# The self-attention loop of a decoder layer: stages of a unit moved to later units, and exponentials put first on ACT

## The chip, the cores and the metric

The kernel runs on one core of one Trainium2 chip. The metric is the time of one execution in device microseconds, taken as the median of several. A core has five engines with instruction queues of their own: PE (matmuls, and transposes done as matmuls), DVE, ACT, POOL, and SP, which issues the DMAs here. They meet only at semaphores, each engine works strictly in the order of its queue, and that order is written out by hand in this kernel.

## The reference

Two decoder layers with layer norms behind each block, on `x` of 2 x 256 rows of 512, with a context of 2 x 512 rows. The change lies in the second layer's self-attention and in the projection of the context's keys and values for the cross-attention that follows:

```python
# second layer, self-attention: 32 heads of 16, causal, with a bias linear in distance
qkv = hidden_states @ w_attn + b_attn
scores = einsum('bqhd,bkhd->bhqk', q, k) / 16 + slopes[:, None, None] * (key - query)   # keys <= query
out = einsum('bhqk,bkhd->bqhd', softmax(scores), v) @ w_proj + b_proj
...
# second layer, cross-attention: the part whose keys and values are made in the same loop
k = rmsnorm((ctx @ k_proj_w.T).reshape(B, 512, 8, 128));  v = (ctx @ v_proj_w.T).reshape(B, 512, 8, 128)
```

## The kernel before

The loop has 8 iterations `i` (`CT`), the first and the last unrolled. Iteration `i` does four heads of the self-attention for both batches and, with them, one tile of 128 context rows of the key and value projection. Its eight units `u` = 0 to 7 are one head of one batch each: `e = u // 4` says which stacked pair of heads, `hd` which of the pair, `b` the batch. A unit passes through these stages, named here as in the text below:

- S(u), on PE, L1714 and L1715: the scores of 256 queries, 128 and 256 columns, into bank 1 or 2 by the parity of `u`.
- M(u), on DVE, L1274: adds the bias, takes row maxima, writes `rowp[u % 2]`.
- E(u), on ACT, L796: two exponentials in place in `rowp`, with sums into `zsum`.
- parts(u), on DVE, L1236 and L1238 (`two_parts`): the probabilities as two 16-bit halves in `phl[u % 2]`.
- TP(u), on PE, L1684: six transposes into bank 3 or 4. out(u): the copy of that bank to `ptb[u % 2]`, on DVE for even `u` (L1243), on ACT for odd `u` (L784).
- PV(u), on PE, L1699: the products with the values, into bank 5. After four units DVE reduces the bank (`rows_sum`, L1248), scales by the sums (`rows_out`, L1255, L1257, L1260) and frees it.

Between them PE does the projection, 48 matmuls of 512 columns in an iteration, a quarter of a projection per unit: CH(u), L1548 to L1550. CH(0) to CH(3) make the keys' two halves in banks 6 and 7, CH(4) to CH(7) the values' halves in the same two banks. So CH(4) waits until DVE has scaled the first key half out of bank 6 (`key_rows(0)`, L1290), which needs ACT's squares (`key_square`, L803), DVE's sums (`key_sum`, L1281 and L1284) and POOL's power (`key_power`, L553). The scaled keys are transposed on PE (`transpose_keys`, L1740) through bank 0 and copied out on ACT (`keys_out`, L809). Bank 0 also carries the transposes of the stacked queries and keys of coming heads (L1674), which ACT copies out (`copy_stack`, L775, L778 and L779) and which POOL has stacked before (`stack_queries` and `stack_keys`, L531 to L544). POOL makes the biases too (`head_bias`, L560). Bank 0 is handed on by a count, `b0_full` and `b0_free`.

The order on the engines before: PE has TP(u-2), S(u), CH(u), PV(u-2), then a transpose into bank 0; DVE has parts(u-1), out(u-2), M(u), then the key work; ACT has out(u-2), E(u), then the rest. In the last iteration `keys_out(0)`, `values_out(0)`, `keys_out(1)` and `values_out(1)` all stand on ACT behind unit 7, and SP starts the loads for the next stage when the last projection matmul is done (`kv_done`, 4 * CT): the first query weights, `bpb` and the mask.

Of the kernel before, what the change touches and what calls it, by code (L numbers as in the profile page):

```python
# [41 lines left out]
def decoder_kernel(nc, x, ctx, ctxT, amask, w0T, m0T, qs, wfT, fbias, centT, asg,  # L42
                   waT, ba, wpT, bp, wqT, wkT, wvT, woT, nw, wbT, bb, raT, br, lb, const, out):
    with ExitStack() as st:
# [397 lines left out]
        def _(pool):  # L442
# [121 lines left out]
            def pool_body(i, odd, last=False):  # L564
                head_bias(i * 4 + 2, 0)
                if not last:
                    pool.wait_ge(b0_full, i * 6 + 4)
                    stack_queries(i * 2 + 2)
                key_power(i, 0)
                if not last:  # L570
                    stack_keys(i * 2 + 2)
                head_bias(i * 4 + 3, 1)
                if not last:
                    context_low(i + 1, 1 - odd)
                key_power(i, 1)
                if not last:
                    head_bias(i * 4 + 4, 0)
                    pool.wait_ge(b0_full, i * 6 + 7)
                    stack(i * 2 + 3)
                    head_bias(i * 4 + 5, 1)  # L580
# [101 lines left out]
        def _(act):  # L682
# [103 lines left out]
            def act_body(i, odd, first=False, last=False):  # L786
# [18 lines left out]
                def keys_out(h):  # L805
                    act.wait_ge(b0_full, i * 6 + (5 if h == 0 else 6 if last else 8))
                    if last:
                        act.wait_ge(kv_done, 4 * CT)
# [11 lines left out]
                for u in range(8):  # L820
                    if u % 2 and u > 1:
                        transposed_out(i, u - 2)
                    elif u == 1 and not first:
                        transposed_out(i - 1, 7)
# [5 lines left out]
                    if u in (1, 3):  # L830
                        key_square(u // 2)
                    if u == 3 and not last:
                        context_high(i + 1, 1 - odd, first)
                    if u == 4 and not last:
                        keys_out(0)
                    if u == 5 and not last:
                        copy_stack(i * 6 + 5, 0, 0)
                    if u == 5 and not last:
                        values_out(0)
                    if u == 6 and not last:  # L840
                        copy_stack(i * 6 + 6, 1, 0)
# [160 lines left out]
        def _(dve):  # L1002
# [262 lines left out]
            def dve_body(i, first=False):  # L1265
                def maxima(u):

                    dve.wait_ge(sc_done, i * 8 + u + 1)
                    if u % 2 == 0:
                        dve.wait_ge(bias_ready, i * 4 + u // 2 + 1)  # L1270
                    dve.sem_inc(dve_passed, 1)
# [14 lines left out]
                def key_rows(h):  # L1286
                    dve.wait_ge(k_power, i * 2 + h + 1)
                    if h or not first:
                        dve.wait_ge(b0_full, i * 6 + (5 if h else 2))
# [5 lines left out]
                for u in range(8):  # L1295
                    if u == 6:
                        rows_sum(i, 0)
                    if u == 2 and not first:
# [9 lines left out]
                    maxima(u)  # L1308
                    if u in (2, 4):
                        key_sum(u // 2 - 1)  # L1310
                    if u == 6:
                        rows_out(i, 0)
                    if u == 2 and not first:
# [8 lines left out]
            dve_body(CT - 1)  # L1322
# [216 lines left out]
        def _(pe):  # L1539
# [165 lines left out]
            def pe_body(i, odd, first=False, last=False):  # L1705
# [30 lines left out]
                def transpose_keys(h):  # L1736
                    pe.wait_ge(k_row, i * 2 + h + 1)
                    pe.wait_ge(b0_free, i * 6 + (4 if h == 0 else 5 if last else 7))
# [4 lines left out]
                for u in range(8):  # L1743
                    if u >= 2:
# [15 lines left out]
                    if u == 7:  # L1760
                        transpose_keys(1)

# [7 lines left out]
            for u in (6, 7):  # L1770
                transpose_probs(CT - 1, u)
            for u in (6, 7):
                probs_values(CT - 1, u)
# [258 lines left out]
```

## Time and profile before

| what | value |
|---|---|
| median of 3 executions | 841.37 us (841.03 to 841.69) |
| the profiled execution | 842.45 us, span 840.6 us |
| the loop, from its first transpose to the first of the stage behind it | 135.16 to 327.25 us, 192.09 us |
| busy in that stretch | PE 176.13, DVE 155.27, ACT 144.77, POOL 97.42 us |
| TensorE's granted clock in that stretch | 0.97 of full speed |

The profiled execution is 1.08 us above the median, and its own time is 1.85 us above its span. A busy engine in these views is one with an instruction in its pipeline, so PE's busy time overlaps itself: a matmul of 512 columns shows 0.39 us and the next one starts 0.23 us after it. Where a duration is wanted, the time from one start to the next is used.

### The profile page before, as it was taken

The numbers are of one execution on the slowest core, as the hardware profiler recorded it, in microseconds if no ns is written. First come the engines' busy times: TensorE is split into PE (matmuls) and PEld (weight loads), VectorE is DVE, ScalarE is ACT, GpSimd is POOL, SyncE is SP. The second block draws the span as 40 slices with busy tenths as digits, with TensorE's granted clock in tenths as the row PEclk, the third lists the DMA queues.
The fourth block names the chain that finished last, engine by engine and source line by source line (L and its number), as shares of the span: only waits on it lengthen the run. The fifth ranks groups of instructions, "written<-read, shape, count | busy, mean of one in ns | idle before, by whom it ended". The sixth has DMA issues, their size and how long they took to land.

```text
span 840.6 us, 14998 instructions
## 1 busy us (share of the span) xinstructions
PE 745.4 (89%) x4637; PEld 621.3 (74%) x4639; DVE 648.6 (77%) x1662; ACT 474.6 (56%) x1081; POOL 343.9 (41%) x332
## 2 busy tenths in 40 slices
PE   4629597999999997779999999999999999999876
PEld 3318486777777775557888888888888888887765
DVE  5987733888888884767887978878789788788665
ACT  2332143877877874357657656666666665666410
POOL 1559255555544542543334422434144332423231
PEclk9868698999999998899999999999999999999988
DMA  8602110000000012102011101110111101020001
GB/s 308 233 9 92 59 54 0 14 14 14 2 11 12 12 51 88 50 1 65 36 51 51 39 12 50 50 50 0 50 50 50 50 0 50 0 100 27 13 1 50
DMA packets 21828, 39.36 MB, mean 47 GB/s; under 512 B 1760, under 2 KB 6368, under 8 KB 21792
## 3 DMA queue, kind: packets, MB, share of 16 engines
q1 hardware_dynamic: 21792, 38.91, 13.4%
q8 instruction: 19, 0.31, 0.1%
q14 instruction: 17, 0.14, 0.1%
HBM read 37.86 MB, written 1.05 MB: 46 GB/s over the span
## 4 chain that ended last, share of the span: by engine, by line
PE 64%; DVE 16%; ACT 7%; issue 6%; POOL 1%; DVEq 0%; POOLq 0%; ACTq 0%
PE bank L1548 17%; PE bank L1550 16%; PE bank L1549 16%; PE bank L1846 6%; DVE ptl L1388 2%; PE bank L1674 2%; ACT rowp L796 1%; PE bank L1684 1%; DVE rowp L1274 1%; ACT wqh L870 1%; PE bank L1817 1%; PE bank L1699 1%; DVE px L1373 1%; ACT px L908 1%; PE bank L1740 1%
## 5 line engine op out<-in xcount | busy, mean ns | idle before, releaser
L908 ACT ACTIVATE px<-px,small 128x512 f32<-128x512 f32 x128 | 91.5, 716 | 122.0 <-DVE small L1373 122.0
L614 POOL TENSOR_TENSOR wol<-stg,woh 128x512 fp32r<-128x512 f32 x32 | 40.5, 1294 | 117.9 <-ACT woh L876 117.9
L1388 DVE TENSOR_TENSOR ptl<-bank,pth 128x512 fp32r<-128x512 f32 x128 | 82.2, 683 | 8.1 <-ACT pth L914 7.0
L1373 DVE CUSTOM_DVE_ANT_0 px<-bank,mk 128x512 f32<-128x512 f32 x128 | 82.7, 682 | 0.9 <-PE bank L1550 0.9
L629 POOL TENSOR_TENSOR small<-small,half 128x4 f32<-128x4 f32 x32 | 36.1, 1128 | 110.7 <-DVE small L1353 110.6
L1548 PE MATMUL bank<-ptl,vh 128*128 128x256 f32 x256 | 74.8, 292 | 3.8 <-issue 1.9
L796 ACT ACTIVATE rowp<-rowp,nrm 128x128 f32<-128x128 f32 (+1 forms) x128 | 57.1, 447 | 34.7 <-DVE nrm L1274 33.9
L1549 PE MATMUL bank<-pth,vl 128*128 128x256 f32 x256 | 72.2, 282 | 0.0
L1550 PE MATMUL bank<-pth,vh 128*128 128x256 f32 x256 | 72.2, 282 | 0.0
L1846 PE MATMUL bank<-cst,px 128*128 128x128 f32 x512 | 70.1, 277 | 2.3 <-DVE px L1382 2.2
L914 ACT ACTIVATE pth<-bank 128x512 fp32r<-128x512 f32 x128 | 69.5, 597 | 2.3 <-PE bank L1846 1.4
L1382 DVE TENSOR_SCALAR px<-px,small 128x512 f32<-128x512 f32 x128 | 62.7, 490 | 4.5
L1846 PEld LDWEIGHTS bank<-cst,px 128*128 128x128 f32 x512 | 57.3, 142 | 6.9 <-DVE px L1382 4.3
L1393 DVE TENSOR_TENSOR otl<-bank,oth 128x256 fp32r<-128x256 f32 x64 | 27.0, 421 | 41.4 <-ACT oth L919 41.0
L1548 PE MATMUL bank<-kl,qth 128*128 128x512 f32 x128 | 56.2, 439 | 0.0
L1548 PEld LDWEIGHTS bank<-ptl,vh 128*128 128x128 f32 x256 | 48.6, 190 | 7.5 <-issue 6.3
L1548 PE MATMUL bank<-wql,xth 128*128 128x512 f32 x128 | 51.9, 405 | 2.4 <-ACT yb L893 1.7
L603 POOL TENSOR_TENSOR wql<-stg,wqh 128x512 fp32r<-128x512 f32 x32 | 43.8, 1402 | 22.2 <-ACT wqh L870 22.2
L1548 PE MATMUL bank<-wol,oth 128*128 128x512 f32 x128 | 50.4, 394 | 1.6 <-DVE xr L1398 1.6
L1549 PE MATMUL bank<-wqh,xtl 128*128 128x512 f32 x128 | 51.3, 400 | 0.0
L1550 PE MATMUL bank<-wqh,xth 128*128 128x512 f32 x128 | 51.1, 399 | 0.0
L1550 PE MATMUL bank<-kh,qth 128*128 128x512 f32 x128 | 50.7, 396 | 0.0
(281 smaller groups left out, 2276.0 us busy)
## 6 DMA issues: line engine op xcount, KB each, us to landing
stg<-in_wqT SPq DMA_DIRECT2D x8, 1024.0 KB, 5.5
stg<-in_woT SPq DMA_DIRECT2D x8, 1024.0 KB, 5.0
waraw<-in_waT SPq DMA_DIRECT2D x1, 3072.0 KB, 15.6
ctxn<-in_ctx SPq DMA_DIRECT2D x2, 1024.0 KB, 14.4
ctr<-in_ctxT SPq DMA_DIRECT2D x8, 256.0 KB, 2.6
wkraw<-in_wkT SPq DMA_DIRECT2D x1, 2048.0 KB, 7.9
wvraw<-in_wvT SPq DMA_DIRECT2D x1, 2048.0 KB, 7.8
m<-in_m0T SPq DMA_DIRECT2D x1, 1024.0 KB, 5.6
```

The costliest lines, as they stand in the source:

```text
L603: pool.tensor_tensor(wql[:, c, :], stg[:, c, :], wqh[:, c, :].bitcast(F32), ALU.subtract)\
L614: pool.tensor_tensor(wol[:, j, :], stg[:, j, :], woh[:, j, :].bitcast(F32), ALU.subtract)\
L796: act.activation(r, r, ACT.Exp, scale=-1.0, bias=nrm[:, 2 * (u % 2) + q:2 * (u % 2) + q + 1], accum_out=zsum[:, z:z + 1]).then_inc(ex_done, 1)
L908: act.activation(px[k][:], px[k][:], ACT.Exp, scale=-1.0, bias=xmx[:, k:k + 1], accum_out=xz[:, k:k + 1]).then_inc(s_exp, 1)
L914: act.activation(pth[:, :, q * P:(q + 1) * P], bank[2 + q][:].rearrange("p (k q) -> p k q", q=P), ACT.Copy).then_inc(p_high, 1)
L1373: dve.tensor_tensor_reduce(px[k][:], bank[at_bank + q][:], mk[:, q, :], -1.0, 3e38, ALU.add, ALU.min, xmx[:, k:k + 1]).then_inc(s_max, 1)
L1382: dve.tensor_scalar(px[k][:], px[k][:], xzi[:, k:k + 1], None, ALU.mult).then_inc(p_norm, 1)
L1388: dve.tensor_tensor(ptl[:, :, cols], bank[2 + q][:].rearrange("p (k q) -> p k q", q=P), pth[:, :, cols].bitcast(F32), ALU.subtract).then_i ...
L1548: pe.matmul(into, lh, rl, start=first, stop=False)
L1549: pe.matmul(into, ll, rh, start=False, stop=False)
L1550: return pe.matmul(into, lh, rh, start=False, stop=last)
L1846: ins = pe.transpose(bank[2 + q][:, n * P:(n + 1) * P], px[k][:, n * P:(n + 1) * P], ident)
```

## The change

Nothing is added or left out in what is computed; the counts that the semaphores wait for are adapted to the new order. On PE a unit is now S(u), TP(u-2), the transpose into bank 0, CH(u), PV(u-3): the value products come a unit later, and the bank-0 transposes stand ahead of the projection. On DVE it is M(u), then `rows_sum`, parts(u-1), out(u-2), the key work: the maxima of a unit come ahead of the parts of the last one. `rows_sum` and `rows_out` move from units 2 and 6 to units 3 and 7. On ACT E(u) comes first, then the copies out of bank 0, then out(u-2); the squares move from units 1 and 3 to 2 and 4, the transposes of the stacked queries and of `transpose_keys(0)` change places.

```diff
@@ pool_body
                 if not last:
-                    pool.wait_ge(b0_full, i * 6 + 4)
+                    pool.wait_ge(b0_full, i * 6 + 3)
                     stack_queries(i * 2 + 2)
                 key_power(i, 0)
                 if not last:
+                    pool.wait_ge(b0_full, i * 6 + 4)
                     stack_keys(i * 2 + 2)
...
                     head_bias(i * 4 + 4, 0)
+                    pool.wait_ge(b0_full, i * 6 + 5)
+                    stack_queries(i * 2 + 3)
                     pool.wait_ge(b0_full, i * 6 + 7)
-                    stack(i * 2 + 3)
+                    stack_keys(i * 2 + 3)
@@ act_body
                 for u in range(8):
-                    if u % 2 and u > 1:
-                        transposed_out(i, u - 2)
-                    elif u == 1 and not first:
-                        transposed_out(i - 1, 7)
                     exponentials(u)
...
-                    if u in (1, 3):
-                        key_square(u // 2)
+                    if u in (2, 4):
+                        key_square(u // 2 - 1)
+                    if u == 4 and not last:
+                        copy_stack(i * 6 + 4, 0, 0)
+                    if u == 5 and not last:
+                        keys_out(0)
+                    if u == 6 and not last:
+                        copy_stack(i * 6 + 6, 1, 0)
+                    if u % 2 and u > 1:
+                        transposed_out(i, u - 2)
+                    elif u == 1 and not first:
+                        transposed_out(i - 1, 7)
@@ dve_body
                         dve.wait_ge(bias_ready, i * 4 + u // 2 + 1)
+                    if not (first and u < 2):
+                        dve.wait_ge(phl_ready, i * 8 + (u - 1))
...
                 for u in range(8):
-                    if u == 6:
+                    maxima(u)
+                    if u == 7:
                         rows_sum(i, 0)
-                    if u == 2 and not first:
+                    if u == 3 and not first:
                         rows_sum(i - 1, 1)
...
-                    maxima(u)
                     if u in (2, 4):
                         key_sum(u // 2 - 1)
-                    if u == 6:
+                    if u == 7:
                         rows_out(i, 0)
@@ pe_body
                 for u in range(8):
+                    scores(u)
                     if u >= 2:
                         transpose_probs(i, u - 2)
                     elif not first:
                         transpose_probs(i - 1, u + 6)
-                    scores(u)
-                    context_half(u // 2, (2, 3) if u % 2 else (0, 1))
-                    if u >= 2:
-                        probs_values(i, u - 2)
-                    elif not first:
-                        probs_values(i - 1, u + 6)
                     if u < 2:
                         transpose_stack(i * 2 + 1, i * 6 + 2 + u, u)
-                    if u == 4:
+                    if u == 5:
                         transpose_keys(0)
-                    if u in (5, 6) and not last:
-                        transpose_stack(i * 2 + 2, i * 6 + u, u - 5)
+                    if u in (4, 6) and not last:
+                        transpose_stack(i * 2 + 2, i * 6 + u, u // 2 - 2)
                     if u == 7:
                         transpose_keys(1)
+                    context_half(u // 2, (2, 3) if u % 2 else (0, 1))
+                    if u >= 3:
+                        probs_values(i, u - 3)
+                    elif not first:
+                        probs_values(i - 1, u + 5)
```

The order of DVE in units 2 and 3, taken from the unrolled last iteration, where no register instruction stands between. Before, from the sum of the first key half in unit 2 to its scaling in unit 3 (the four L1274 rows are M(3)):

```order
L1281 TENSOR_REDUCE nrm<-yb 128x4
L1284 TENSOR_SCALAR nrm<-nrm 128x4
L1255 TENSOR_SCALAR nrm<-nrm 128x8
L1257 RECIPROCAL nrm<-nrm 128x8
L1260 TENSOR_TENSOR ao<-orow,nrm 128x4x32
L1236 TENSOR_SCALAR phl<-rowp 128x384
L1238 SCALAR_TENSOR_TENSOR phl<-rowp,phl 128x384
L1274 ISA rowp,nrm<-bank,bias 128x128
L1274 ISA nrm 128x1
L1274 ISA rowp,nrm<-bank,bias 128x256
L1274 ISA nrm 128x1
L1290 TENSOR_TENSOR yb<-bank,nrm 128x512
```

Now, from behind the same sum (in the changed file the lines up to `rows_out` are three lower, those behind it five; the four L1279 rows are M(3), L1251 is `rows_sum`, L1239 and L1241 are parts(2)):

```order
L1279 ISA rowp,nrm<-bank,bias 128x128
L1279 ISA nrm 128x1
L1279 ISA rowp,nrm<-bank,bias 128x256
L1279 ISA nrm 128x1
L1251 TENSOR_REDUCE orow<-bank 128x128
L1239 TENSOR_SCALAR phl<-rowp 128x384
L1241 SCALAR_TENSOR_TENSOR phl<-rowp,phl 128x384
L1258 TENSOR_SCALAR nrm<-nrm 128x8
L1260 RECIPROCAL nrm<-nrm 128x8
L1263 TENSOR_TENSOR ao<-orow,nrm 128x4x32
L1295 TENSOR_TENSOR yb<-bank,nrm 128x512
```

M(3) moved ahead of `rows_sum`, parts(2) and `rows_out`, which now all stand between the maxima and the scaling of the keys, and `rows_sum` came from unit 2.

The end of the loop on PE, unit 7 of the last iteration and what follows it. Before (L1714 and L1715 are S(7), L1548 to L1550 CH(7), L1740 the second transpose of keys, the 12 of L1684 TP(6) and TP(7)):

```order
L1714 MATMUL bank<-kzb_120,qt_117 128x128
L1715 MATMUL bank<-kzb_120,qt_117 128x256
L1548 MATMUL bank<-wvl,cth_110 128x512
L1549 MATMUL bank<-wvh,ctl_106 128x512
L1550 MATMUL bank<-wvh,cth_110 128x512
L1548 MATMUL bank<-wvl,cth_110 128x512
L1549 MATMUL bank<-wvh,ctl_106 128x512
L1550 MATMUL bank<-wvh,cth_110 128x512
L1699 MATMUL bank<-v_100,ptb 128x48 x6
L1740 MATMUL bank<-cst,yb 128x128 x4
L1684 MATMUL bank<-idh,phl 128x128 x12
L1699 MATMUL bank<-v_100,ptb 128x48 x12
```

Now (L1719 and L1720 are S(7), L1689 TP(5) and then TP(6), L1745 the transpose of keys):

```order
L1719 MATMUL bank<-kzb_120,qt_117 128x128
L1720 MATMUL bank<-kzb_120,qt_117 128x256
L1689 MATMUL bank<-idh,phl 128x128 x6
L1745 MATMUL bank<-cst,yb 128x128 x4
L1553 MATMUL bank<-wvl,cth_110 128x512
L1554 MATMUL bank<-wvh,ctl_106 128x512
L1555 MATMUL bank<-wvh,cth_110 128x512
L1553 MATMUL bank<-wvl,cth_110 128x512
L1554 MATMUL bank<-wvh,ctl_106 128x512
L1555 MATMUL bank<-wvh,cth_110 128x512
L1704 MATMUL bank<-v_100,ptb 128x48 x6
L1689 MATMUL bank<-idh,phl 128x128 x6
```

The second transpose of keys, which waits for `keys_out(0)` on ACT, moved from behind CH(7) to ahead of it.

## Rows read from the trace of the kernel before

**Rows 1.** PE in order of time: start us, us, engine, line, operation, shapes, idle before.
```profile
146.18 0.30 PE L1714 MATMUL bank<-kzb,qt 128*128 128x128 f32 x1
...
168.43 0.31 PE L1714 MATMUL bank<-kzb,qt 128*128 128x128 f32 x1
...
213.94 0.31 PE L1714 MATMUL bank<-kzb,qt 128*128 128x128 f32 x1
...
216.12 0.31 PE L1714 MATMUL bank<-kzb,qt 128*128 128x128 f32 x1
...
218.58 0.51 PE L1684 MATMUL bank<-idh,phl 128*128 128x128 f16 x6 [0.46 <-DVE phl L1238]
...
219.74 0.50 PE L1548 MATMUL bank<-wvl,cth 128*128 128x512 f32 x1 [0.35 <-DVE yb L1290]
...
222.54 0.31 PE L1714 MATMUL bank<-kza,qt 128*128 128x128 f32 x1
...
225.20 0.31 PE L1714 MATMUL bank<-kzb,qt 128*128 128x128 f32 x1
...
304.39 0.31 PE L1714 MATMUL bank<-kzb,qt 128*128 128x128 f32 x1
```

**Rows 2.** DVE in order of time, units 2 and 3 of iteration 3.
```profile
213.35 0.56 DVE L1248 TENSOR_REDUCE orow<-bank 128x128 f32<-128x384 f32 x1 [0.40 <-PE bank L1699]
...
217.75 0.78 DVE L1238 SCALAR_TENSOR_TENSOR phl<-rowp,phl 128x384 f16<-128x384 f32 x1
218.45 0.28 DVE L1274 CUSTOM_DVE_ANT_0 rowp<-bank,bias 128x128 f32<-128x128 f32 x1
...
219.00 0.68 DVE L1290 TENSOR_TENSOR yb<-bank,nrm 128x512 f32<-128x512 f32 x1
```

**Rows 3.** ACT in order of time, iterations 2 and 3.
```profile
205.54 0.59 ACT L779 ACTIVATE kzb<-bank 64x512 fp32r<-64x512 f32 x1
206.16 0.81 ACT L784 ACTIVATE ptb<-bank 128x768 f16<-128x768 f16 x1
...
219.66 0.58 ACT L803 ACTIVATE yb<-bank 128x512 f32<-128x512 f32 x1
```

**Rows 4.** POOL in order of time, units 2 and 3 of iteration 3.
```profile
216.75 1.01 POOL L553 TENSOR_TENSOR nrm<-nrm,half 128x4 f32<-128x4 f32 x1 [1.29 <-DVE nrm L1284]
217.72 0.40 POOL L541 CAST sk<-kr 128x256 fp32r x1
218.30 0.81 POOL L544 TENSOR_TENSOR sk<-kr,sk 128x256 fp32r<-128x256 f32 x1 [0.19 <-POOL sk L541]
219.25 0.83 POOL L560 TENSOR_TENSOR bias<-cst 128x384 f32<-128x384 f32 x1
```

**Rows 5.** DVE lines: operations, count, least/median/greatest ns, first and last start.
```profile
L1238 DVE SCALAR_TENSOR_TENSOR phl<-rowp,phl x64: 557/559/1616, 141.7 to 321.5; 128x384 f16<-128x384 f32 x64
...
L1353 DVE TENSOR_SCALAR small<-small x32: 170/170/291, 356.9 to 742.9; 128x4 f32<-128x4 f32 x32
```

**Rows 6.** POOL and DVE in order of time, behind the loop.
```profile
355.89 1.29 POOL L624 TENSOR_TENSOR vl<-vf,vh 128x512 fp32r<-128x512 f32 x1
...
356.92 0.29 DVE L1353 TENSOR_SCALAR small<-small 128x4 f32<-128x4 f32 x1
```

**Rows 7.** The end of the loop: PE, SP and DVE in order of time.
```profile
322.27 1.01 PE L1740 MATMUL bank<-cst,yb 128*128 128x128 f32 x4 [1.86 <-ACT kf L809]
...
325.46 0.42 PE L1699 MATMUL bank<-v,ptb 128*128 128x48 bf16 x6 [0.47 <-ACT ptb L784]
...
320.41 0.51 SPq L408 DMA_DIRECT2D bpb<-in_bp  x1
...
328.64 1.29 DVE L1331 TENSOR_TENSOR atl<-bank,ath 128x512 fp32r<-128x512 f32 x2 [1.45 <-ACT ath L863]
```

**Rows 8.** Stretch at the end: busy of each engine, granted clock, DMA share, GB/s.
```profile
322.00:324.00 2.00, 1.73 (x13) 1.70 (x14) 0.06 (x2) 1.29 (x4) 1.15 (x1) 0.59 0.95 341
```

**Rows 9.** DMA issue: KB, median us from issue to landing.
```profile
bpb<-in_bp SPq DMA_DIRECT2D x1, 256.0 KB, 5.8
```

More of the change, by code:

```diff
@@ L805, in keys_out @@
                 def keys_out(h):
-                    act.wait_ge(b0_full, i * 6 + (5 if h == 0 else 6 if last else 8))
-                    if last:
+                    act.wait_ge(b0_full, i * 6 + ((5 if last else 6) if h == 0 else 6 if last else 8))
+                    if last and h:
                         act.wait_ge(kv_done, 4 * CT)
@@ L829, in act_body @@
                         copy_stack(i * 6 + 3, 1, 1)
-                    if u in (1, 3):
-                        key_square(u // 2)
+                    if u in (2, 4):
[10 more added lines that the diff above has]
+                        transposed_out(i - 1, 7)
                     if u == 3 and not last:
                         context_high(i + 1, 1 - odd, first)
[L834 to L838, printed above, removed]
+                    if u == 6 and not last:
                         values_out(0)
-                    if u == 6 and not last:
-                        copy_stack(i * 6 + 6, 1, 0)
                     if u >= 4 and last:
@@ L1263, in rows_out, with dve_body @@
                                   ALU.mult).then_inc(o_out, 1)
-            def dve_body(i, first=False):
+            def dve_body(i, first=False, last=False):
                 def maxima(u):
@@ L1288, in key_rows @@
                     if h or not first:
-                        dve.wait_ge(b0_full, i * 6 + (5 if h else 2))
+                        dve.wait_ge(b0_full, i * 6 + ((5 if last else 6) if h else 2))
                     dve.tensor_tensor(yb[:, 0, :].rearrange("p (g d) -> p g d", d=HD),
@@ L1307, in dve_body @@
                         transposed_out(i - 1, 6)
-                    maxima(u)
                     if u in (2, 4):
                         key_sum(u // 2 - 1)
-                    if u == 6:
+                    if u == 7:
                         rows_out(i, 0)
-                    if u == 2 and not first:
+                    if u == 3 and not first:
                         rows_out(i - 1, 1)
@@ L1321, in _ @@
                 dve_body(j * 2 + 2)
-            dve_body(CT - 1)
+            dve_body(CT - 1, last=True)
             two_parts(CT - 1, 7)
@@ L1737, in transpose_keys @@
                     pe.wait_ge(k_row, i * 2 + h + 1)
-                    pe.wait_ge(b0_free, i * 6 + (4 if h == 0 else 5 if last else 7))
+                    pe.wait_ge(b0_free, i * 6 + ((4 if last else 5) if h == 0 else 5 if last else 7))
                     for g in range(4):
@@ L1769, in _ @@
             pe_body(CT - 1, 1, last=True)
[L1770 to L1773, printed above, removed]
+            transpose_probs(CT - 1, 6)
+            probs_values(CT - 1, 5)
+            transpose_probs(CT - 1, 7)
+            probs_values(CT - 1, 6)
+            probs_values(CT - 1, 7)
             def transpose_ao(t):
```

## Prediction

> **What bounds the loop now.** I read the loop's stretch first (the table above), then PE in order of time, to see where it stands still, then DVE, ACT and POOL around those places. PE is the busiest engine, but it does not run through. In the starts of S(2) over the iterations [rows 1] the reader is to see the period: 168.43 to 304.39 us in six iterations, 22.66 us each. A unit that runs freely takes 2.18 us (S(2) to S(3), 213.94 to 216.12), one with a transpose into bank 0 takes 2.66 (222.54 to 225.20), so such a transpose is 0.48. Two units of the first kind and six of the second make 20.32 us of work. The other 2.34 us are waits. Two of them can be read directly: 0.46 before TP(2), for parts(2), and 0.35 before CH(4), for `key_rows(0)` [rows 1]; the rest lies in units 4, 7 and 0, at copies that ACT and DVE bring late. So the loop is limited by the ping-pong between engines, and up to 2.3 us an iteration could be had.
>
> **What the change removes.** DVE no longer waits for E(u) before it can take the next maxima, and PV has a unit more until its copy must be there. I cost the waits in units 7 and 0 at nothing in the new order; the unit of slack hides them.
>
> **What it adds.** CH(4) still waits for `key_rows(0)`, and that has moved. In the old order DVE goes from `rows_sum` at 213.35 to the end of `key_rows(0)`, and CH(4) starts at 219.74 [rows 1, 2]: 6.39 us, in which DVE does `rows_sum`, parts(1), out(0), M(2), `key_sum`, `rows_out`, parts(2), M(3), `key_rows` and waits for no other engine after its first start. The new order has exactly these nine pieces between S(2) and CH(4), but begins with M(2), so none of them can start ahead of S(2). Before, they began 0.59 us ahead of it.
>
> The new stretch from S(2) to CH(4):
> - S(2) until DVE has it: 0.50, an estimate. TP(2) and S(4) together last from 218.58 to 219.39, the end of PE's work ahead of its 0.35 wait [rows 1], and S is the larger part.
> - the nine pieces, 6.39 less 0.22: parts(2) there took 0.78 for L1238 where the median is 0.56 [rows 2, 5], which comes back below at its new place. 6.17.
> - `key_sum` waits a little for ACT: M to the end of the square is 1.79 us (218.45 to 220.24) [rows 2, 3], but E(2) now stands behind two key copies and out(7), 0.62 from start to start and 0.81, of which some 0.1 lies beside the next operation [rows 3]. These end 1.21 + 1.24 + 0.71 = 3.16 us after M(1), half a microsecond behind M(2), where E takes up its input 0.3 behind M. 0.15, an estimate.
> - the collision of DVE with POOL: 0.80, worked out next.
>
> Sum 7.62. PE has 5.47 us to do in this stretch: 219.74 less 213.94 less the two waits is 4.99, and the transpose of stacked queries, 0.48, now stands ahead of CH(4). So PE waits 2.15 us at CH(4), in place of 2.34 us in several places. An iteration is 20.32 + 2.15 = 22.47 us, 0.19 less than now; six of them give 1.1 us.
>
> **The collision.** When POOL's cast ran from 217.72 to 218.12 [rows 4], L1238 started at 217.75 and ended 0.41 behind the cast, its own 0.56 later than a start 0.15 ahead of the cast's end [rows 2, 5]: one waits until the other lets go. That holds for small operations too: L1353 on 4 columns takes 0.17, and took 0.29 when it met POOL's L624, ending 0.03 behind it [rows 5, 6]. Power, which reads only 4 columns, starts right behind `key_sum`; the cast follows 0.97 later, the subtraction 0.58 after that, then the bias [rows 4]. In the old order M(3) and `key_rows`, which read a bank, lay beside them. In the new order M(3), 0.55, and `rows_sum`, about 0.5, pass first, and then parts(2) and `rows_out` meet cast, subtraction and bias one after another: L1238 loses 0.1, L1255 about 0.5 behind the subtraction of 0.81, L1260 about 0.2 behind the bias of 0.83. At least 0.1 of this is sure from the L1238 row; the most is the whole of subtraction and bias, 1.6. I take 0.80, since L1255 is the same kind of operation as L1353.
>
> The Trainium skill, page "SBUF — State Buffer", section "Who interferes with whom", says that a VectorE instruction in a two-port mode, or with two inputs in SBUF, shares a port with GpSimd, and that the one that comes second is blocked for the whole of the other's instruction. The trace agrees, with 0.78 us for 0.56 and 0.29 for 0.17. By that rule `rows_out` is blocked and the stretch is 7.62 us; if only L1238 were, it would be 6.9.
>
> **The first iteration** has no `rows_sum` and no `rows_out` of an earlier one. The stretch is 7.62 - 0.5 - 0.8 - 0.7 - 0.15, 5.5 us, no longer than PE's own 5.47. From S(2) to the next S(2) I take 20.3 and 0.4 for the copies that ACT and POOL then bring late, 20.75, against 22.25 now (146.18 to 168.43) [rows 1]: 1.5 us gained. Bounds: 1.9, and 0.8 if PE waits for POOL's first stacks, whose transposes now stand ahead of CH(0).
>
> **The end of the loop** loses. Here `keys_out(0)` stands on ACT behind E(7), out(5) and the last weight copy. PE waited 1.86 us for it, until 322.27 [rows 7], with CH(7) already done. Now the transpose of keys stands ahead of CH(7), so CH(7) is done after the wait. I put the transpose 18.1 us behind the last S(2) (bounds 17.4, if POOL's weight subtractions do not meet DVE's parts(5), and 19.3 if they do so twice); it is 322.27 - 304.39 = 17.88 now [rows 1, 7]. From there to PV(7) it is 3.19 us now (325.46) [rows 7]. In the new order: the transpose 0.5, CH(7) 1.4 (a unit's 2.18 less 0.8 for S, TP and PV), and behind CH(7) on ACT `keys_out(1)`, `values_out(1)` and out(7), two copies of about 0.6 and one of 0.81 [rows 3] with their hand-overs, about 2.2: 4.1 us at the 2.4 GHz level. After the 1.86 us of standing still the granted clock was 0.59 in the two microseconds from 322 [rows 8], that is mostly the 1.2 GHz level. PE will stand still longer, some 3 us, so part of this is at half speed: with all of PE's share doubled it would be 6.0 us. I take 5.5. The end costs 0.2 + 2.3 = 2.5 us.
>
> SP issues the next stage's loads behind the last projection matmul. `bpb` was issued at 320.41 and landed 5.8 us later [rows 7, 9], 2.4 us ahead of L1331, at 328.64, which waits for it [rows 7]. The last projection matmul moves some 5 us behind, L1331 only 2.5, so that slack is used up: 0 to 0.7 us, I take 0.4.
>
> **Sum** against the profiled execution's 842.45 us: - 1.5 - 1.1 + 2.5 + 0.4 = + 0.3, 842.8 us. The median of the runs is 1.08 us lower, so it becomes 841.7 us: no change.
>
> **Rivals.**
> - The port is not contested, because POOL's work falls elsewhere. The stretch is 6.82, the iteration 21.67, six of them gain 5.9 in place of 1.1: 836.9 us. For it: POOL's order moves too. Against: power is released by `key_sum` and DVE's pieces follow the same sum, so the two keep step. 0.18.
> - The change does what its words say: CH(4) finds its bank free and PE runs through at 20.32 us. 6 x 2.34 = 14.0 gained instead of 1.1: 828.8 us. Against it speaks 6.17 us of DVE work, with no wait in it, beside 5.47 of PE's. 0.06.
> - Slower, by the end alone: parts(5) and the weight subtractions collide twice, as L1238's greatest 1616 ns [rows 5] shows can happen, the transpose comes 19.3 behind S(2), and all of CH(7) runs at 1.2 GHz. That is 1.2 + 0.5 more, and the later loads another 0.5: 843.9 us. It decides once the transpose comes later than 18.9. 0.19.
> - Slower, by bank 0: copies of ACT, which stand behind exponentials now, hand bank 0 on late, 0.3 us an iteration in units 5 to 0: 843.5 us. Against it: ACT is busy in 144.77 of the loop's 192.09 us (the table above). 0.11.
> - The forecast: 0.46.
>
> **Numbers.** What a measurement of this kernel can tell from no change is about 0.2%, 1.7 us: 839.7 to 843.0. Faster takes the first two rivals and a little of the forecast's own spread, 0.25; slower the next two, 0.29; no change 0.46. The range reaches to the first rival and beyond the third, where both slow ones meet, 836.9 to 845.7; the forecast's own is 839.5 to 843.5.
>
> **What would show it.** The starts of S(2) lie 22.3 to 22.6 us apart; PE has one long wait an iteration, 1.5 to 2.5 us ahead of CH(4), released by DVE's L1295, and none for `ptb`. On DVE parts no longer waits for ACT. L1258 and L1263 (`rows_out`) are longer than 0.17 and 0.29. In the last iteration PE waits some 3 us ahead of L1745, and CH(7) behind it is partly at half speed; the first `atl` (L1331 before) is released by the `bpb` transfer. The prediction is wrong if the wait at CH(4) is under 1 us, or if ACT's copies hold bank 0 in every iteration.

## The result, and the profile after

The changed kernel is slower: 865.74 us median (862.36 to 867.40) against 841.53, now of four executions. The estimated ratio is 1.0264, with a 95% interval of 1.0225 to 1.0303; the quotient of the two medians, 1.0288, lies inside it. The forecast was 841.7, its range ended at 845.7. The profiled execution took 864.86 us, with a span of 863.0. The difference of the spans, 22.4 us, by stretches (the starts of the same instructions in both traces):

| stretch | before | after | forecast |
|---|---|---|---|
| start to the first S(2) | 146.18 | 148.28 | same |
| first S(2) to S(2) | 22.25 | 21.34 | 20.75 |
| one of the next six iterations, mean | 22.66 | 25.25 | 22.47 |
| last S(2) to PV(7) | 21.07 | 24.73 | 23.6 |
| PV(7) to the first `atl` | 3.18 | 3.53 | 3.6 |
| first `atl` to the end of the span | 511.96 | 513.61 | same |

The six iterations bring 15.5 us of it. The first and the last stretch, 2.1 and 1.65 us, hold the same instructions in both kernels, save for the order of units 0 and 1, and they are not put down to the change: over all runs below the first takes 145.9 to 150.0 us and the last 509.6 to 514.2, and in e2 and e5, which are the changed kernel up to there, the first takes 146.3 and 146.2. First PE in order of time, the rows that answer to [rows 1] (columns as there):

```profile
148.28 0.22 PE L1719 MATMUL bank<-kzb,qt 128*128 128x128 f32 x1
...
169.62 0.31 PE L1719 MATMUL bank<-kzb,qt 128*128 128x128 f32 x1
...
220.22 0.31 PE L1719 MATMUL bank<-kzb,qt 128*128 128x128 f32 x1
...
222.50 0.31 PE L1719 MATMUL bank<-kzb,qt 128*128 128x128 f32 x1
...
225.26 0.34 PE L1704 MATMUL bank<-v,ptb 128*128 x6 [0.51 <-DVE orow L1251]
...
226.61 0.51 PE L1689 MATMUL bank<-idh,phl 128*128 128x128 f16 x6 [0.54 <-DVE phl L1241]
...
229.26 0.79 PE L1553 MATMUL bank<-wvl,cth 128*128 128x512 f32 x1 [1.70 <-DVE yb L1295]
229.85 0.63 PE L1554 MATMUL bank<-wvh,ctl 128*128 128x512 f32 x1
...
231.99 0.46 PE L1704 MATMUL bank<-v,ptb 128*128 x6
...
321.13 0.31 PE L1719 MATMUL bank<-kzb,qt 128*128 128x128 f32 x1
```

The long wait ahead of CH(4) is where the forecast put it, and `key_rows(0)` (now L1295) ends it. But from S(2) at 220.22 to CH(4) at 229.26 it is 9.04 us, not 7.62, with two more waits on the way, for `rows_sum` and for parts(2); it is 9.04 or 9.05 in all six iterations. And CH(4) then takes 2.73 us (229.26 to 231.99), each matmul 0.63 long where it was 0.39. The stretch on DVE and POOL, answering to [rows 2] and [rows 4], one fence per engine:

```profile
221.01 0.29 DVE L1279 CUSTOM_DVE_ANT_0 rowp<-bank,bias 128x128 f32<-128x128 f32 x1 [0.83 <-PE bank L1720]
...
224.93 0.51 DVE L1239 TENSOR_SCALAR phl<-rowp 128x384 f16<-128x384 f32 x1
225.47 1.09 DVE L1241 SCALAR_TENSOR_TENSOR phl<-rowp,phl 128x384 f16<-128x384 f32 x1
226.48 0.79 DVE L1258 TENSOR_SCALAR nrm<-nrm 128x8 f32<-128x8 f32 x1
...
227.67 0.94 DVE L1263 TENSOR_TENSOR ao<-orow,nrm 128x128 f32 x1 [0.17 <-DVE nrm L1260]
228.53 0.68 DVE L1295 TENSOR_TENSOR yb<-bank,nrm 128x512 f32<-128x512 f32 x1
```
```profile
223.86 1.01 POOL L553 TENSOR_TENSOR nrm<-nrm,half 128x4 f32<-128x4 f32 x1 [2.50 <-DVE nrm L1289]
224.82 0.40 POOL L541 CAST sk<-kr 128x256 fp32r x1
225.41 0.73 POOL L544 TENSOR_TENSOR sk<-kr,sk 128x256 fp32r<-128x256 f32 x1 [0.19 <-POOL sk L541]
226.10 1.14 POOL L560 TENSOR_TENSOR bias<-cst 128x384 f32<-128x384 f32 x1
227.20 1.26 POOL L477 TENSOR_TENSOR ctl<-ctr,cth 128x512 fp32r<-128x512 f32 x1
```

Read the two side by side: the cast meets L1239, the subtraction L1241, the bias L1258, and `context_low` L1263. The four take 0.51, 1.09, 0.79 and 0.94 us, where alone they take 0.35, 0.56, 0.16 and 0.29 (the first experiment's rows): 1.97 us lost. Then the granted clock (busy time of PE, its weight loads, DVE, ACT, POOL, then the clock, DMA share, GB/s), around CH(4) of iterations 3 and 4:

```profile
222.00:229.00 7.00, 4.52 (x41) 3.10 (x39) 6.62 (x15) 3.01 (x9) 4.41 (x5) 1.00 0.00 0
229.00:232.00 3.00, 2.73 (x7) 1.83 (x7) 2.82 (x10) 1.95 (x6) 0.03 (x1) 0.55 0.00 0
...
248.00:257.00 9.00, 6.29 (x54) 4.50 (x52) 8.53 (x23) 4.59 (x15) 4.41 (x5) 1.00 0.00 0
```

Behind the wait the clock is mostly at its 1.2 GHz level in iteration 3, and stays at 2.4 in iteration 4 behind the same wait. S(4) to S(5), which holds CH(4), is 6.63, 5.35, 6.69, 5.30, 6.31 and 5.36 us in the six iterations. Last the end of the loop, answering to [rows 7]:

```profile
339.83 0.67 ACT L812 ACTIVATE kf<-bank,nrm 128x512 f32<-128x512 f32 x1
...
340.64 0.63 PE L1745 MATMUL bank<-cst,yb 128*128 128x128 f32 x4 [3.06 <-ACT kf L812]
...
342.11 0.63 PE L1554 MATMUL bank<-wvh,ctl 128*128 128x512 f32 x1
...
345.86 0.32 PE L1704 MATMUL bank<-v,ptb 128*128 128x48 bf16 x6 [0.66 <-ACT ptb L787]
...
343.62 0.51 SPq L408 DMA_DIRECT2D bpb<-in_bp  x1
...
349.39 1.29 DVE L1336 TENSOR_TENSOR atl<-bank,ath 128x512 fp32r<-128x512 f32 x2 [1.91 <-DMA bpb<-in_bp]
```

PE waits 3.06 us for the transpose of keys, part of CH(7) behind it runs at half speed, and the first `atl` waits for `bpb`. Three of the four executions of one later run, e4, took 871 us at a lower granted clock than its fourth, 857.36 us, so its time is not compared.

### The profile page after: what moved, and what is told of

It is laid out like the page before. It is cut to its first block, busy times and chain, and to the rows that moved or that the text cites. A ratio compares the mean times of both kernels' runs of the same rounds, so it can differ in the third digit from the quotient of the medians.

```text
span 863.0 us, 15024 instructions
## 1 busy us (share of the span) xinstructions
PE 759.4 (88%) x4639; PEld 628.8 (73%) x4639; DVE 663.2 (77%) x1662; ACT 471.1 (55%) x1081; POOL 345.7 (40%) x332
## 4 chain that ended last, share of the span: by engine, by line
PE 63%; DVE 18%; issue 7%; ACT 4%; POOL 2%; DMA 1%; DVEq 0%; POOLq 0%; ACTq 0%; SPq 0%
PE bank L1553 17%; PE bank L1555 16%; PE bank L1554 16%; PE bank L1852 6%; DVE ptl L1393 2%; PE bank L1679 1%; PE bank L1689 1%; DVE phl L1241 1%; DVE phl L1239 1%; ACT wqh L873 1%; PE bank L1823 1%; DVE rowp L1279 1%; ACT px L911 1%; DVE px L1378 1%; PE bank L1720 1%
## 5 line engine op out<-in xcount | busy, mean ns | idle before, releaser
L1279 DVE CUSTOM_DVE_ANT_0 rowp<-bank,bias 128x128 f32<-128x128 f32 (+1 forms) x128 | 40.6, 354 | 28.8 <-PE bank L1720 24.3
```

The lines of the kernel that those rows point to most:

```text
L1279: dve.tensor_tensor_reduce(rowp[:, u % 2, cols], bank[1 + u % 2][:, cols], bias[:, u // 2 % 2, cols], -1.0, 3e38, ALU.add, ALU.min, nrm[:, ...
```

## The experiments

Theory P: DVE's operations collide with POOL's. Theory K: the stand-still at CH(4) costs a second time through the clock. Theory C: the chain behind S(2) is too long even alone. Theory T: the end. The kernel before was timed with each series; its median was 842.5 to 846.4 us, so ratios are compared. Period and stretch are means of six iterations in the profiled execution.

| run | us | ratio to before (95%) | period | S(2) to CH(4) | last S(2) to PV(7) |
|---|---|---|---|---|---|
| kernel before | 841.53 to 846.37 | 1 | 22.66 | 5.80 | 21.07 |
| changed kernel | 865.74 | 1.0264 (1.0225 to 1.0303) | 25.25 | 9.04 | 24.73 |
| e1 POOL late | 852.76 | 1.0121 (1.0056 to 1.0185) | 23.24 | 7.10 | 23.53 |
| e2 keys first | 854.19 | 1.0133 (1.0068 to 1.0198) | 24.11 | 7.10 | 24.58 |
| e3 DVE's old order | 881.68 | 1.0443 (1.0380 to 1.0507) | 27.49 | 8.13 | 26.89 |
| e4 end | 871.00 | not compared | 26.91 | 9.04 | 21.09 |
| e5 filler | 860.80 | 1.0177 (1.0116 to 1.0239) | 24.71 | 9.06 | 25.86 |
| e6 chain start | 867.75 | 1.0240 (1.0197 to 1.0283) | 26.22 | 8.93 | 23.39 |
| e7 three | 845.22 | 1.0008 (0.9984 to 1.0032) | 23.15 | 7.01 | 20.49 |
| e8 four | 848.24 | 1.0031 (1.0007 to 1.0055) | 23.71 | 6.34 | 20.35 |
| e9 light, changed | 846.50 | 1.0018 (0.9984 to 1.0053) | 22.24 | 7.12 | 23.27 |
| e10 light, before | 837.37 | 0.9911 (0.9879 to 0.9943) | 22.00 | 5.54 | 20.44 |
| e11 gated, changed | 841.42 | 0.9964 (0.9947 to 0.9982) | 22.72 | 7.18 | 20.61 |
| e12 gated, before | 840.84 | 0.9950 (0.9922 to 0.9978) | 22.17 | 5.53 | 21.10 |
| e13 light chain | 839.98 | 0.9950 (0.9928 to 0.9972) | 21.53 | 6.41 | 23.65 |
| e14 gated chain | 837.50 | 0.9920 (0.9888 to 0.9951) | 21.95 | 6.40 | 20.02 |
| e15 gated chain, keys | 839.04 | 0.9940 (0.9915 to 0.9966) | 22.15 | 5.73 | 19.87 |

**e1: POOL's stacks behind `key_rows(0)`.**
```diff
@@ pool_body
                     pool.wait_ge(b0_full, i * 6 + 4)
+                    pool.wait_ge(k_row, i * 2 + 1)
                     stack_keys(i * 2 + 2)
```


> Edit: POOL waits for key_rows(0) before it stacks the keys, so that stack_keys, the bias and context_low leave the stretch from S(2) to CH(4). Theory P (the two-port collision with POOL is what the stretch lost beyond the forecast): S(2) to CH(4) falls from 9.0 us to about 7.4, which is what it takes in the last iteration, where POOL does none of the three; 1.65 us in each of six iterations, about 10 us, and up to 4 more if CH(4) then never runs at half speed: 852 to 856 us. Theory C (the nine DVE pieces in a row are too long whatever POOL does): under 2 us gained, 864 us, because POOL's work meets the next parts instead.

The stretch fell to 7.07 to 7.14 us, the period by 2.0, and none of these six CH(4) ran at half speed (the 0.60 us that this gives back is part of the 2.0). DVE in the same place (lines are one higher here):

```profile
221.82 0.35 DVE L1240 TENSOR_SCALAR phl<-rowp 128x384 f16<-128x384 f32 x1
222.20 0.56 DVE L1242 SCALAR_TENSOR_TENSOR phl<-rowp,phl 128x384 f16<-128x384 f32 x1
222.68 0.16 DVE L1259 TENSOR_SCALAR nrm<-nrm 128x8 f32<-128x8 f32 x1
...
223.25 0.29 DVE L1264 TENSOR_TENSOR ao<-orow,nrm 128x128 f32 x1 [0.17 <-DVE nrm L1261]
223.46 0.68 DVE L1296 TENSOR_TENSOR yb<-bank,nrm 128x512 f32<-128x512 f32 x1
```

All four have their short durations again, and the stretch lost 1.90 to 1.97 us, theory P's sum. POOL's work now meets parts(3) (L1242 1.10) and later ones, so the period is still 0.6 above that of before. Over six iterations L1242 takes 0.76 us in the mean here and 0.77 in the changed kernel, so parts lose nearly as much as there: what a collision costs depends on what waits behind it.

**e2: `key_rows` ahead of `rows_out` on DVE.**
```diff
@@ dve_body
+                    if u in (3, 5):
+                        key_rows(u // 2 - 1)
                     if u == 7:
                         rows_out(i, 0)
                     if u == 3 and not first:
                         rows_out(i - 1, 1)
-                    if u in (3, 5):
-                        key_rows(u // 2 - 1)
```

> Edit: on DVE key_rows stands ahead of rows_out in unit 3, nothing else. Theory C (what matters is what stands between S(2) and key_rows(0) on DVE): rows_out, 2.0 us with its two blocked operations (0.79, 0.20, 0.94 and a gap), leaves the stretch; S(2) to CH(4) 9.0 -> 7.1 us, about 11 us gained, more if CH(4) then keeps the 2.4 GHz level: 850 to 855 us. Rival (DVE as a whole is the bound, so that M(4) behind comes as late as before): under 2 us gained, 864 us, with the wait moved from CH(4) to TP(3) or S(5)'s unit.

As theory C expected, 7.10 us. But the last operation of `rows_out` is blocked as before (L1263, 0.96 us; L1258 takes 0.19, as the bias now runs beside `key_rows`, which reads a bank) and makes M(4) and what follows late: S(5) to S(6) is 3.97 us in place of 2.66. Of the 1.94 us gained in the stretch and some 0.6 of clock at CH(4), 1.14 stay in the period.

**e3: DVE's old order with the new PE and ACT.**
```diff
@@ dve_body
-                    maxima(u)
                     if u == 7:
                         rows_sum(i, 0)
...
                         transposed_out(i - 1, 6)
+                    maxima(u)
```


> Edit: DVE goes back to parts(u-1), out(u-2), M(u) in each unit; rows_sum and rows_out stay in units 3 and 7, PE and ACT keep their new order. If the maxima put first on DVE are the cause (parts(1) can again begin ahead of S(2)): the loop's period falls from 25.25 us to 22.7 or less, and only the end of the loop stays slow: 845 to 850 us. Rival (PE's or ACT's new order is the cause): the period stays above 24.5 us and the time above 860 us.

The rival's bounds hold, and it is the slowest run of all, slower than with DVE's new order, so that order isn't by itself the cause. The stretch is 0.9 us shorter than in the changed kernel. The loss lies in unit 5: S(5) to S(6) is 3.9 to 6.5 us in place of 2.66. There PE waits for bank 0, and CH(5) behind the wait runs at half speed in four of the six iterations:

```profile
240.60 1.11 PE L1745 MATMUL bank<-cst,yb 128*128 128x128 f32 x4 [2.07 <-ACT qt L778]
```

L778, ACT's copy of the stacked queries out of bank 0, stands behind E(4) and the second square, and E(4) waits for M(4), which on DVE stands behind parts(3) and out(2) again. It is the mechanism of the prediction's rival on bank 0, in another order than the one it was named for. The new orders of DVE and ACT belong together.

**e4: the end as before**: in the last iteration `transpose_keys(1)` stands behind CH(7) and PV(4).
```diff
@@ pe_body
-                    if u == 7:
+                    if u == 7 and not last:
                         transpose_keys(1)
...
+                    if u == 7 and last:
+                        transpose_keys(1)
```


> Edit: in the last iteration alone transpose_keys(1) stands behind CH(7) and PV(4) again. Theory T (the end costs what CH(7) loses behind the wait for keys_out(0)): from the last S(2) to PV(7) 24.7 us becomes about 22.7, 2 us gained: 863.7 us. Rival (the end is late because the copies on ACT are, whatever PE does in between): under 0.7 us gained.

The end went from 24.73 to 21.09 us: from the transpose to PV(7) 5.22 became 2.71, which is theory T, and the transpose itself came 1.13 earlier, because here CH(4) of the last iteration ran at full clock. The pair e9 and e11, with the changed and the old end, shows the same: 5.39 and 2.70 us behind transposes that come 17.88 and 17.91 behind S(2). In the trace of e4 S(4) to S(5) is 6.6 to 6.7 us in all six iterations, behind the same 1.70 us wait, and the clock is at half for some 6 us from a CH(4) on:

```profile
206.00:209.00 3.00, 3.00 (x13) 2.09 (x13) 2.46 (x9) 1.95 (x6) 0.40 (x1) 0.50 0.00 0
209.00:212.00 3.00, 3.00 (x18) 2.71 (x16) 1.97 (x6) 1.64 (x6) 1.87 (x3) 0.51 0.01 3
```

**e5: more work for PE inside the wait.**
```diff
-                for t in range(T):
+                for t in list(range(T)) * times:
                     ins = pe.transpose(bank[0][:, t * P:(t + 1) * P], src[:, t, :], ident)
...
-                        transpose_stack(i * 2 + 2, i * 6 + u, u // 2 - 2)
+                        transpose_stack(i * 2 + 2, i * 6 + u, u // 2 - 2, 5 if u == 4 else 1)
```


> Edit: the four transposes of stacked queries that stand ahead of CH(4) are done five times over (same data, same place in bank 0): 1.44 us more work for PE in each of seven iterations, inside its wait for key_rows(0); nothing else. Theory K (the stand-still ahead of CH(4) sometimes lowers the granted clock, and CH(4) then runs at the 1.2 GHz level): S(2) to CH(4) stays 9.04 us, no CH(4) runs at half speed any more, S(4) to S(5) is 5.3 us in every iteration in place of 5.3 and 6.3 to 6.7: 3 to 4 us faster than the changed kernel, 860 to 863 us, and its runs lie closer together. Rival (the clock has other causes): half of the CH(4) still run at 0.43 us a matmul, the time stays at 865 to 867 us or above.

```profile
225.62 2.35 PE L1679 MATMUL bank<-cst,sq 128*128 128x128 f32 x20
227.94 0.50 PE L1553 MATMUL bank<-wvl,cth 128*128 128x512 f32 x1
228.28 0.39 PE L1554 MATMUL bank<-wvh,ctl 128*128 128x512 f32 x1
```

Twenty transposes in place of four, CH(4) no later behind S(2) (9.06), its matmuls 0.39 us long, and S(4) to S(5) 5.35 to 5.37 us in all six iterations. The period fell by 0.54 us, as theory K says. The first iteration, which has no such wait, pays 1.6, and the end, where the edit adds nothing, took 25.86 in place of 24.73, with all of CH(7) at half speed. The times don't lie closer together (855.9 to 866.5), and the intervals of this ratio and the changed kernel's overlap, so it is the trace that shows this. The Trainium skill, page "TensorE: Matmul & The Clock Gate", section "HAM oscillation — how this bites in real kernels", describes a wait that comes back in every pass and lets each pass start at the lower clock; three of the six iterations of the changed kernel agree, with 2.73, 2.73 and 2.35 us against 1.50 for CH(4), and the other three don't.

**e6: the chain starts earlier**: in unit 2 parts(1) ahead of M(2), the square ahead of E(2).
```diff
@@ dve_body
+                    if u == 2:
+                        two_parts(i, 1)
                     maxima(u)
...
-                    if u:
+                    if u and u != 2:
                         two_parts(i, u - 1)
@@ act_body
+                    if u == 2:
+                        key_square(0)
                     exponentials(u)
...
-                    if u in (2, 4):
-                        key_square(u // 2 - 1)
+                    if u == 4:
+                        key_square(1)
```


> Edit: in unit 2 alone DVE does parts(1) ahead of M(2) again, where it stands still for 0.83 us, and ACT squares the first key half ahead of E(2) in place of behind it. Theory C (the chain is too long because its first piece can't start before S(2)): parts(1), 0.86 us, leaves the stretch; S(2) to CH(4) 9.04 -> 8.2 us, some 5 us faster than the changed kernel, about 860 us. Rival (POOL's power follows key_sum, so POOL's work comes earlier too and collides with the same DVE pieces): the stretch still loses 2.0 us to it, which is in the 8.2; if the collision grows, the stretch stays above 8.8.

The stretch stays above 8.8 (8.84 to 8.99), the rival's number, at a place that it didn't name: the 0.83 us in which DVE stood still is no free place, because parts(1) now meets POOL's stacks of queries. Four of the six CH(4) also run at half speed, so the period is 26.22. DVE, then POOL (S(2) started at 224.31):

```profile
223.15 1.12 DVE L1243 SCALAR_TENSOR_TENSOR phl<-rowp,phl 128x384 f16<-128x384 f32 x1
224.19 0.55 DVE L1241 TENSOR_SCALAR phl<-rowp 128x384 f16<-128x384 f32 x1
224.77 1.09 DVE L1243 SCALAR_TENSOR_TENSOR phl<-rowp,phl 128x384 f16<-128x384 f32 x1
225.78 0.28 DVE L1281 CUSTOM_DVE_ANT_0 rowp<-bank,bias 128x128 f32<-128x128 f32 x1
...
223.80 0.73 POOL L531 CAST sq<-qr 128x256 fp32r x1
224.71 0.73 POOL L534 TENSOR_TENSOR sq<-qr,sq 128x256 fp32r<-128x256 f32 x1 [0.19 <-POOL sq L531]
```

**e7 and e8: e1, e4 and e6 together; and with e2.**

> Edit: POOL's stacks behind key_rows(0), the start of the chain as in the run before, and the end of the loop as before, together. If the three causes add: S(2) to CH(4) 7.1 - 0.86 = 6.25 us against 5.5 of PE's work, the loop's period 22.2 to 22.4 us, no half speed, the last S(2) to PV(7) 21 us: 836 to 840 us. Rival (a new wait takes the place: the stacked keys come late for unit 6, as they did by 0.5 us with POOL's stacks put back alone): period 22.8 or more, 842 us or above.

> Edit: as the run before, and key_rows(0) ahead of rows_out. If the stretch is what counts: S(2) to CH(4) 5.5 to 5.7 us, PE without a wait there, period 21.7 to 22.2 us, 833 to 838 us. Rival (rows_out then meets POOL's stacks, which start behind the same key_rows(0), and M(4) comes late): period no better than in the run before, 838 us or above.

e7 is as fast as the kernel before, through the end and POOL; the stretch missed its 6.25, as in e6, and the rival on the period was right (23.15), not through late stacks but through TP(4), which waits 0.5 us for parts(4), late behind parts(3) (L1244, 1.09 us) and a sum (L1292 on 128x4, 0.87 for 0.17) that collide. In e8 the rival held: the stretch is 6.34, and the period no better.

**e9 and e10: POOL's work cut**, in the changed kernel and in the one before: `few` columns in `stack_queries`, `stack_keys` and `head_bias`; the other columns of heads 2 and up are left out.
```diff
...
-                pool.tensor_tensor(bias[:, slot, :], cst[:, K_REL:K_REL + KQ],
+                few = KQ if isinstance(m, int) and m < 2 else 8
+                pool.tensor_tensor(bias[:, slot, 0:few], cst[:, K_REL:K_REL + few],
...
```


> Edit: the changed kernel with POOL's casts, subtractions and biases of heads 2 and up cut to a few columns (their results are left out; context_low, key_power and all that the other engines do stay whole). Theory P (the loss of the loop is DVE's collisions with POOL): with almost nothing left to collide, S(2) to CH(4) is 7.1 to 7.4 us, the period 22.0 to 22.6 us, no half speed, and the kernel is within 6 us of the kernel before with the same cut (the end of the loop accounts for 3.7 us of that): 843 to 848 us. Rival O (the order itself is worse, with or without POOL): the period stays above 24 us, over 12 us slower than the kernel before with the same cut.

> Edit: the same cut in the kernel before. It collides little as it is (1.6 us of DVE's time at most is seen in an iteration), so theory P expects little: period 22.66 -> 22.0 to 22.5 us, 837 to 841 us. Rival (the old order loses as much to POOL): period under 21.5 us, below 834 us.

The decisive pair. The period of the changed kernel falls by 3.0 us (0.6 of it the clock, as no CH(4) is slow), that of the kernel before by 0.66, and 0.24 is left between them. The times are 9.1 us apart, more than the 6 expected: the loop and its end make 4.9 of that (0.6 in the first iteration, 1.5 in six, 2.8 at the end), the rest lies outside. Lines on DVE over most of the loop (count, busy us, mean ns, idle before), first of the changed kernel, then of e9 (L1244 and L1242 are the same lines there):

```profile
L1241 DVE SCALAR_TENSOR_TENSOR phl<-rowp,phl 128x384 f16<-128x384 f32 x47 | 36.1, 767 | 1.6
L1239 DVE TENSOR_SCALAR phl<-rowp 128x384 f16<-128x384 f32 x48 | 21.2, 442 | 0.1
...
L1246 DVE COPY ptb<-bank 128x768 f16<-128x768 f16 x24 | 13.2, 549 | 0.0
```
```profile
L1244 DVE SCALAR_TENSOR_TENSOR phl<-rowp,phl 128x384 f16<-128x384 f32 x45 | 25.5, 566 | 1.5
...
L1242 DVE TENSOR_SCALAR phl<-rowp 128x384 f16<-128x384 f32 x45 | 15.9, 354 | 0.1
L1249 DVE COPY ptb<-bank 128x768 f16<-128x768 f16 x23 | 12.7, 550 | 0.0
```

The copy out of a bank doesn't change, the parts do: 0.20 and 0.09 us each, 2.3 us in the eight units of an iteration. In the kernel before they take 0.64 and 0.40 us in the mean, so some 1.0 of the 2.3 was lost to POOL before the change too.

**e11 and e12: POOL gated**, all its work whole. Each bias, stack and `context_low` waits until the parts of a given unit are done; e11 has the end of e4 too.
```diff
+            def behind_parts(i, u):
+                pool.wait_ge(phl_ready, i * 8 + u + 1)
...
+                behind_parts(i, 0)
                 head_bias(i * 4 + 2, 0)
...
```


> Edit: the changed kernel with the end of the loop as before, and POOL held back so that each bias, stack and context_low starts only when the parts of a given unit are done (stack_keys behind key_rows(0), context_low behind parts(4)): its work falls beside M and out, which read a bank. Theory P: S(2) to CH(4) 7.1 us, parts near 0.56 for L1241 in most units, period 21.8 to 22.6 us, 836 to 842 us. Rival (POOL's work only collides elsewhere, or comes late for the transposes of the stacks): period 23 us or more, 845 us or above.

> Edit: the same holding back of POOL in the kernel before. Theory P: its few collisions go, 0.1 to 0.4 us an iteration: 839 to 841 us. Rival (the delay makes the stacks late): 843 us or above.

Here POOL's work is whole and starts later, not sooner, and 2.5 of the 3.0 us come back all the same: it is the meeting with DVE that costs, not POOL's lateness. The period, 22.72, is just outside what was expected. e11 is faster than the changed kernel and, by 0.36% in the ratio, than the one before; its six iterations aren't shorter (22.72 against 22.66); the first gains 1.1 us and the end 0.5, so most of the 0.36% lies outside the loop. e12 does as well without the change, and its period fell by 0.49, more than expected: the kernel before lost to POOL too.

**e13: e6's edit with POOL's work cut; e14: e6's edit with POOL gated in another way (below; a bias now stands ahead of the stacked keys) and the end of e4; e15: e14 with e2's edit.**
```diff
@@ pool_body
+                behind_parts(i, 1)
                 head_bias(i * 4 + 2, 0)
...
+                behind_parts(i, 3)
+                head_bias(i * 4 + 3, 1)
...
-                head_bias(i * 4 + 3, 1)
...
+                    behind_parts(i, 4)
+                    context_low(i + 1, 1 - odd)
...
```

> Edit: POOL's work cut as in the two light runs, and in the changed order parts(1) ahead of M(2) and the square ahead of E(2). Theory C (the wait that is left at CH(4) is the length of the chain behind S(2)): S(2) to CH(4) 7.1 -> 6.25 us, period 22.24 -> 21.4 to 21.7 us, 840 to 843 us. Rival (another piece takes the time, such as E(2) that now comes behind the square, or M(3) that waits for S(3)): S(2) to CH(4) stays above 6.7 and the period above 22.0 us.

> Edit: all of POOL's work whole, but held back to units in which DVE reads banks (biases and stacks behind parts(1), (3), (5), (6), (7), context_low behind parts(4)), the end of the loop as before, parts(1) ahead of M(2), the square ahead of E(2). Theory: S(2) to CH(4) 6.3 to 6.6 us, period 21.7 to 22.3 us, 836 to 840 us. Rival (the gates only move the collisions): period 22.7 us or more, 841 us or above.

> Edit: as the run before, and key_rows(0) and key_rows(1) ahead of rows_out. Theory: S(2) to CH(4) 5.6 to 5.9 us, PE all but without a wait there, period 21.3 to 21.9 us, 832 to 837 us. Rival (PE then waits for TP(2) or PV(0), which need parts(2) and rows_sum of the same chain): no more than 1 us better than the run before.

With next to nothing to collide with, parts(1) leaves the chain as theory C said: 7.12 to 6.41 us, the period 0.71 shorter. e14 keeps that with all of POOL's work, 0.80% faster than the kernel before. Its S(2) and CH(4) in iteration 3:

```profile
210.34 0.31 PE L1731 MATMUL bank<-kzb,qt 128*128 128x128 f32 x1
...
216.72 0.50 PE L1565 MATMUL bank<-wvl,cth 128*128 128x512 f32 x1 [0.42 <-DVE yb L1305]
```

6.38 us, and of the wait 0.42 is left. e15 takes it away and loses more in units 5 and 6 (S(5) to S(6) 3.4, S(6) to S(7) 3.1 us): its rival's number, in other units than named.

## Why the prediction was wrong

The step that failed is "the collision: 0.80", which measured 1.97 us, and with it the claim that an iteration has no other loss.

- **Collision.** Mechanism, place and blocked lines were right (L1258 and L1263 longer than 0.17 and 0.29), the size was not: 1.97 us, beyond the bound of 1.6. That bound counted subtraction and bias alone. But each operation that DVE loses time on lets POOL go one further: the bias met L1258, not L1260, and then `context_low`, which the sum didn't have, met L1263. The rule of the Trainium skill that the prediction weighed (page "SBUF — State Buffer", section "Who interferes with whom") was right for the 128x8 operation too, which took 0.79 us and ended 0.03 behind the bias; not every row agrees, as `key_power` in e7 holds up no operation beside it (last section). So DVE and POOL hold each other up without any semaphore, where the section on the chip lets engines meet only at those.
- **The hand-over S(2) to DVE**, put at 0.50, is 0.79 (220.22 to 221.01). With 1.17 of collision too little and 0.29 here, the stretch is 9.04 in place of 7.62, but for 0.04; the 0.15 for a wait of `key_sum` on ACT didn't come, the nine pieces took 0.11 more.
- **Clock.** The prediction had it for the end of the loop only. In the loop it costs 0.6 us an iteration (S(4) to S(5), 5.94 in the mean against 5.34 in the three undisturbed), and e5 takes 0.54 of it away.
- **Other units at nothing.** "The unit of slack hides them" held in part: units 7 and 0 took 3.19 and 3.01 us before, 2.71 and 2.89 after, where 2.66 is work; the rest is lost in units 5, 6 and 1, which the sum had without a wait. S(5) to the next S(2) is 13.94 us in the mean against 13.30 of work. It is 13.99 in e5, where no CH(4) is slow, and 13.46 in e9, so it is mostly POOL again. Sum per iteration: 1.42 + 0.60 + 0.64 and 0.12 elsewhere make the 2.78 between 22.47 and 25.25.
- **The chain** was right: nine pieces that can't start ahead of S(2), 7.1 us without collisions against PE's 5.5 (e1, e9), and shorter by a piece when the piece leaves (e13). PE's one long wait there, none for `ptb`, and parts that no longer wait for ACT came as said; two waits of 0.5 us that it didn't name, for `rows_sum` and parts(2), came with it.
- **First iteration**: 0.9 us gained, not 1.5, within the bounds of 1.9 and 0.8.
- **End.** The mechanism was right. The transpose came 19.51 us behind S(2), outside 17.4 to 19.3, because CH(4) of that iteration ran at half speed; from there to PV(7) it was 5.22 against 5.5. `bpb` releases the first `atl`, 0.35 against 0.4. Together 4.0 lost, not 2.9.
- **Rivals.** "The port is not contested" was the wrong way round; the two slower rivals put the loss at the end and at bank 0, and neither at the collision ahead of CH(4).

Still open: why the clock falls behind some waits of 1.70 us and not behind others, and what makes the time outside the loop differ from run to run; 3.75 of the 22.4 us lie there.

## What to carry to other kernels

When an order changes on DVE, lay POOL's rows beside the new order and price the operations that were held up here: those with two SBUF inputs, and TENSOR_SCALAR between SBUF buffers, down to 128x4. A collision moves both engines, so follow it until POOL's queue is empty, and ask at each what waits behind it. Holding POOL back until DVE reads banks gained 0.5% in the kernel before; with the new order, e6's edit and the old end the whole came to 0.8%. A wait of PE that comes back in each iteration is priced with its clock, and work put into such a wait cost nothing in the six iterations of e5 that have it.

## What the runs showed of the hardware

- Not all of POOL's time blocks. In e7 `key_power`, 1.01 us on 128x4, overlaps both parts, and these keep 0.35 and 0.56:

```profile
202.66 0.35 DVE L1242 TENSOR_SCALAR phl<-rowp 128x384 f16<-128x384 f32 x1
203.04 0.56 DVE L1244 SCALAR_TENSOR_TENSOR phl<-rowp,phl 128x384 f16<-128x384 f32 x1
...
202.27 1.01 POOL L553 TENSOR_TENSOR nrm<-nrm,half 128x4 f32<-128x4 f32 x1
```

- Not every operation of DVE is held up. Beside `context_low` (227.20 to 228.46 in the changed kernel) the reciprocal L1260, at 227.30, keeps its 0.20 us, and the TENSOR_REDUCE of a key half in e7, at 223.92 beside POOL's bias (223.06 to 224.20), its 0.67.
- The loss is on both sides: POOL's bias took 1.14 us where it started beside L1241 (226.10, L1241 until 226.56), and 0.83 in [rows 4]. In e2, where L1258 comes only after it, it is 1.14 too.
- Equal waits don't always lower the clock: behind waits of 1.70 us three of six CH(4) were slow in the changed kernel's trace, four in that of e6, all six in that of e4.
